# Probabilities times values in 32-column output blocks, three buffers of stacked halves, and shifted matrices through DRAM

### Which function is being tuned?

```python
# 1. autocorrelation attention: circular correlation of q and k by FFT, the mean over heads,
#    top 11 delays, softmax of them, v rolled by each delay and summed
x = x + xattn(layernorm(x), ctx, ctx)
# 2. inside ffn_d1, on h = layernorm(x): causal attention, 16 heads of 8
q, k = rope(n @ Wq.T), rope(latent @ Wuk.T)        # n = rmsnorm(h), latent = layernorm(n @ Wdkv.T)
attn = softmax(where(causal, q @ k.T / sqrt(8), -inf))
h = h + (attn @ v) @ Wo.T                          # v = latent @ Wuv.T
# 3. experts: argmax over 4 gates, y = W2[e] relu(W1[e] h + b1[e]) + b2[e]
x = x + h + moe(rmsnorm(h))
```

### What was edited?

The values of a head lie in a matrix 32 columns wide, zero but for the head's own eight columns and a column of ones (two heads share a block of 32), and its product goes to one of four blocks of 32 partitions of the bank, in such an order that neighbouring products go to different blocks. The weighted values come out by partition of feature; two more turns on TensorE (four transposes, VectorE's reciprocal and product by token, two transposes) bring them to the layout of the output product. `probs` gets eight buffers, and units 0 to 3 of a batch are weighed at u = 4 and 5. The stacked halves `qs` and `ks` get three buffers instead of two, and `stack` is split so that the halves of q leave ahead of the first row of maxima. The loop over steps is written out. The softmax row is written to DRAM once and the shifted matrices are read from there by two DMAs, instead of eight from SBUF. Buffers share a new `arena`, and the experts' stage has its own memory instead of that of `vst`. The two filling products ahead of the last `finish` are gone.

```diff
-RING = 4
+RING = 8
 CHUNK = 2 * (T + P)
+STACKS = 3
 UNITS = H // 2
+TILE = 32
+WEIGH = {4: (0, 1), 5: (2, 3), 6: (4,), 7: (5,)}
 MAXU = 3 * H // 4
 
...
-        vst = sb("vst", [P, 2, TT, H, P])
-        qs = sb("qs", [SROWS, 2, H, T], F16)
-        ks = sb("ks", [SROWS, 2, H, T], F16)
+        vst = sb("vst", [P, 2, TT, H, TILE])
+        qs = sb("qs", [SROWS, STACKS, H, T], F16)
+        ks = sb("ks", [SROWS, STACKS, H, T], F16)
...
+        def head_of(slot):
+
+            return 8 * (slot // 8) + 2 * (slot % 4) + slot // 4 % 2
...
+        doubled = nc.dram_tensor("doubled", (B, 2 * T), F32, kind="Internal").ap()
+
+        def shifted(par):
+
+            return bass.AP(doubled.tensor, doubled.offset + 2 * T * par + T - S + 1, [[1, S], [4 * T, PAIRS], [1, T]])
...
-        def steps(eng, first, last):
-
-            for i in range(first, 2):
-                yield i, i % 2
-            with eng.Fori(1, 3) as pair:
-                yield 2 * pair, 0
-                yield 2 * pair + 1, 1
-            for i in range(6, last + 1):
+            return 0 <= b < B
+
+        def steps(first, last):
+
+            for i in range(first, last + 1):
...
+        def stack(sp, b, n):
+
+            wait(sp, sc_pe, UNITS * (b - STACKS + 1))
+            sp.wait_ge((q_ok, k_ok)[n], b + 1)
+            for c in range(4):
+                part = c // 2 if n == 0 else c % 2
+
+                sp.dma_start((qs, ks)[n][DH * c:DH * c + DH, b % STACKS, :, :], parts[:, n, part, :]).then_inc(
+                    stack_in, 16)
...
-            for b in range(0, B, 2):
-                run = soft[b:b + 1, 193:194]
-                src = bass.AP(run.tensor, run.offset, [list(run.ap[0]), [1, S], [1, T]])
-                sp.dma_start(circ[0:S, b // 2, :], src).then_inc(circ_in[b], 16)
+            sp.dma_start(doubled, soft[:]).then_inc(doubled_out, 16)
+            sp.wait_ge(doubled_out, 16)
+            sp.dma_start(circ[0:S, :, :], shifted(0)).then_inc(circ_in[0], 16)
...
+                if has(i + 2):
+                    stack(sp, i + 2, 0)
                 if has(i + 1):
                     m_row(sp, i + 1, 1 - par, 0)
                 if has(i + 2):
-                    stack(sp, i + 2, par)
+                    stack(sp, i + 2, 1)
                 if has(i + 1):
...
+        def out_of_bank(act, b):
+
+            act.wait_ge(av_pe, UNITS * (b + 1))
+            wait(act, turned_pe, b)
+            act.activation(avs[:], AV, ACT.Copy).then_inc(av_sb, 1)
+
+        def attended(act, b):
+
+            act.wait_ge(back_pe, b + 1)
+            wait(act, fin_pe, b)
+            act.activation(attnT[:], AV[:, 0:T], ACT.Copy).then_inc(attn_ok, 1)
...
             pe.wait_ge(mask_ok, 2 * n + 2)
             if u == 0:
-                wait(pe, av_sb, b)
+                wait(pe, attn_ok, b)
                 pe.wait_ge(v_sb, b + 1)
-            for j in range(2):
-                h = 2 * u + j
-                out = weighted(b)[:, h // 8]
-                pe.matmul(out, vst[:, par, 0, h, :], probs[:, u % RING, T * j:T * j + T], start=(h % 8 == 0),
-                          stop=False, skip_group_check=True)
-                ins = pe.matmul(out[:, P:T], vst[:, par, 1, h, :], probs[:, u % RING, 2 * T + P * j:2 * T + P * j + P],
-                                start=False, stop=(h % 8 == 7), skip_group_check=True)
+            first = T * (u // 4)
+            for key, (at, n, from_) in enumerate(((0, T, 0), (P, P, 2 * T))):
+                for j in range(2):
+                    slot = 2 * u + j
+                    q = TILE * (slot % 4)
+                    ins = pe.matmul(AV[q:q + TILE, first + at:first + T], vst[:, par, key, head_of(slot), :],
+                                    probs[:, u, from_ + n * j:from_ + n * j + n], start=(slot < 4 and key == 0),
+                                    stop=(slot >= 12 and key == 1), skip_group_check=True)
             ins.then_inc(av_pe, 1)
+
+        def turn_weighted(pe, b):
+
+            pe.wait_ge(av_sb, b + 1)
+            for t in range(TT):
+                for r in range(2):
+                    at = P * (2 * t + r)
+                    ins = pe.transpose(AV[:, at:at + P], avs[:, T * r + P * t:T * r + P * t + P], ident[:])
+            ins.then_inc(turned_pe, 1)
+
+        def turn_back(pe, b):
+
+            pe.wait_ge(nat_ok, b + 1)
+            for t in range(TT):
+                ins = pe.transpose(AV[:, P * t:P * t + P], nat[:, P * t:P * t + P], ident[:])
+            ins.then_inc(back_pe, 1)
...
-                    if u >= 2 and has(i):
-                        weigh(pe, i, par, u - 2)
+                    if u in WEIGH and has(i):
+                        for unit in WEIGH[u]:
+                            weigh(pe, i, par, unit)
...
-                        keep_warm(WARM_FINISH)
+                        turn_weighted(pe, i - 1)
+                        turn_back(pe, i - 1)
...
+                    if u == 2 and has(i - 1) and has(i):
+                        turn_weighted(pe, i - 1)
+                    if u == 3 and has(i - 1) and has(i):
+                        turn_back(pe, i - 1)
...
-        def sums_inverse(dve, b, c):
-
-            dve.wait_ge(av_sb, b + 1 if c < 2 or has(b + 1) else b + 2)
-            dve.reciprocal(rec[:, P * c:P * c + P], avs[P // 2:P, P * c:P * c + P]).then_inc(rec_ok, 1)
-
-        def normalize(dve, b, c):
-
-            dve.wait_ge(rec_ok, 4 * b + c + 1)
-            wait(dve, fin_pe, b)
-            n, at = c // 2, P * (c % 2)
-            dve.tensor_tensor(attnT[64 * n:64 * n + 64, at:at + P], avs[0:P // 2, P * c:P * c + P],
-                              rec[:, P * c:P * c + P], ALU.mult).then_inc(attn_ok, 1)
+        def normalize(dve, b):
+
+            dve.wait_ge(turned_pe, b + 1)
+            wait(dve, nat_ok, b)
+            of = AV.rearrange("p (n c) -> p n c", c=TILE)
+            dve.reciprocal(rec[:].rearrange("p (n g) -> p n g", g=2), of[:, :, 2 * DH:2 * DH + 2]).then_inc(rec_ok, 1)
+            dve.wait_ge(rec_ok, b + 1)
+            dve.tensor_tensor(nat[:].rearrange("p (n g d) -> p n g d", g=2, d=DH),
+                              of[:, :, 0:2 * DH].rearrange("p n (g d) -> p n g d", g=2),
+                              rec[:].rearrange("p (n g d) -> p n g d", g=2, d=1).broadcast_to([P, H, 2, DH]),
+                              ALU.mult).then_inc(nat_ok, 1)
```

More of the change, by code:

```diff
@@ L25 @@
 WARM_MAXIMA = 2
-WARM_FINISH = 2
 WARM_EXPERTS = 6
@@ L74, in build @@
         X = sb("X", [P, NT, D])
-        XB = sb("XB", [P, NT, D])
+        arena = sb("arena", [P, 3 * NT * D])
+        XB = arena[:, 0:NT * D].rearrange("p (n d) -> p n d", d=D)
         XN = sb("XN", [P, NT, D])
@@ L90, in build @@
         flat = sb("flat", [P, T])
-        kd = sb("kd", [P, 4, 512])
-        prod = sb("prod", [P, 4, 512])
+        kd = arena[:, NT * D:2 * NT * D].rearrange("p (n c) -> p n c", n=4)
+        prod = arena[:, 2 * NT * D:3 * NT * D].rearrange("p (n c) -> p n c", n=4)
         cross = sb("cross", [P, 2, PAIRS, 2])
@@ L98, in build @@
         tot = sb("tot", [B, 4])
-        circ = sb("circ", [P, PAIRS, T])
+        circ = arena[:, NT * D:NT * D + PAIRS * T].rearrange("p (n t) -> p n t", n=PAIRS)
         def tiles(a, par, g):
@@ L107, in build @@
         identb = sb("identb", [P, P], BF16)
-        ones16 = sb("ones16", [P, 2 * H * T // P], F16)
+        ones16 = sb("ones16", [P, STACKS * H * T // P], F16)
         causal = sb("causal", [P, 4, P], BF16)
@@ L126, in build @@
         latT = sb("latT", [L, T])
-        vst = sb("vst", [P, 2, TT, H, P])
-        qs = sb("qs", [SROWS, 2, H, T], F16)
-        ks = sb("ks", [SROWS, 2, H, T], F16)
+        vst = sb("vst", [P, 2, TT, H, TILE])
+        qs = sb("qs", [SROWS, STACKS, H, T], F16)
+        ks = sb("ks", [SROWS, STACKS, H, T], F16)
         mx = sb("mx", [P, 2, TT, H])
         mneg = sb("mneg", [H // 2, 2, T], F16)
-        probs = sb("probs", [P, RING, CHUNK])
+        probs = arena[:, 0:RING * CHUNK].rearrange("p (n c) -> p n c", n=RING)
         avs = sb("avs", [P, 2 * T])
-        rec = sb("rec", [P // 2, 2 * T])
+        rec = sb("rec", [P, 2 * H])
+        nat = sb("nat", [P, T])
         attnT = sb("attnT", [P, T])
@@ L140, in build, with pairs_of @@
         AV = PS[:, 6, :]
-        def blocks(a, first):
-            return bass.AP(a.tensor, a.offset + first, [list(a.ap[0]), [P * H // 2, 2 * TT], [P + DH, H // 2], [1, DH]])
+        def head_of(slot):
+            return 8 * (slot // 8) + 2 * (slot % 4) + slot // 4 % 2
+        def pairs_of(a, first, apart, n):
+            return bass.AP(a.tensor, a.offset + first, [list(a.ap[0]), [2 * TILE, TT * H // 2], [apart, 2], [1, n]])
         MISC = PS[:, 7, :]
@@ L192, in build @@
         yl = sb("yl", [P, 2, P], F16)
-        late, used = vst[:].rearrange("p a t h c -> p (a t h c)"), 0
+        late, used = sb("late", [P, RING3 * (ROW + 2 * D) + 2 * HK * P]), 0
         def view(*shape):
@@ L231, in build @@
```

(79 more changed lines are left out.)

26 lines of the change are left out of this document (3 added, 23 removed).

### What did one profiled run look like?

How to read it: one execution, slowest core, us unless ns; L and a number is a source line. 1 busy time by engine, 2 the same in 40 slices (tenths; PEclk the granted TensorE clock), 3 DMA queues, 4 the chain that set the end, 5 groups by cost and what they waited for, 6 DMA issues and landing times. The chain is left out here.

```text
span 371.4 us, 7044 instructions
## 1 busy us (share of the span) xinstructions
PE 313.9 (85%) x1909; PEld 217.9 (59%) x1910; DVE 213.3 (57%) x597; ACT 122.3 (33%) x290; POOL 163.9 (44%) x342
## 2 busy tenths in 40 slices
PE   1778634579999999999999999999999974888884
PEld 1523323243567776767767676776776852378883
DVE  3868222326526586597596696696663675165552
ACT  1022002221323353543634543634425421143330
POOL 8598010201223333624724734635326374146664
PEclk9999955565559999999999999999999997899998
DMA  8900472110200100200200201201100011333210
GB/s 275 346 1 1 17 34 50 28 28 0 60 0 0 47 13 2 57 2 17 74 0 31 57 0 40 46 0 52 36 0 29 3 39 62 100 88 87 85 52 18
DMA packets 18584, 17.43 MB, mean 47 GB/s; under 512 B 2168, under 2 KB 16504, under 8 KB 18432
## 3 DMA queue, kind: packets, MB, share of 16 engines
q1 hardware_dynamic: 15136, 9.01, 11.0%
q10 hardware_dynamic: 2048, 4.96, 5.3%
q0 software_dynamic: 1376, 3.16, 2.6%
HBM read 8.25 MB, written 4.27 MB: 34 GB/s over the span
## 5 line engine op out<-in xcount | busy, mean ns | idle before, releaser
L580 POOL TENSOR_SCALAR_AFFINE_SELECT probs<-probs 128x256 f32<-128x256 f32 x128 | 50.4, 417 | 109.3 <-ACT probs L491 108.9
L756 PE MATMUL PS<-probs,vst 128*128 128x256 f32 x256 | 82.1, 403 | 1.6 <-POOL probs L580 1.3
L491 ACT ACTIVATE probs<-PS 128x768 f32<-128x768 f32 x64 | 51.7, 810 | 87.0 <-PE PS L742 87.0
L1130 DVE TENSOR_REDUCE mx<-PS 128x2 f32<-128x512 f32 x64 | 42.5, 683 | 20.6 <-PE PS L777 19.9
L758 PEld LDWEIGHTS PS<-probs,vst 128*128 128x128 f32 x256 | 49.8, 194 | 7.0
L758 PE MATMUL PS<-probs,vst 128*128 128x128 f32 x256 | 50.0, 278 | 0.0
L756 PEld LDWEIGHTS PS<-probs,vst 128*128 128x128 f32 x256 | 39.6, 195 | 6.0 <-POOL probs L580 1.5
L1115 DVE RECIPROCAL rec<-avs 64x128 f32<-64x128 f32 x32 | 30.1, 945 | 12.1 <-ACT avs L508 9.8
L1133 DVE TENSOR_REDUCE mx<-PS 128x4 f32<-128x512 f32 x32 | 22.0, 689 | 22.2 <-PE PS L784 22.0
L1053 PE MATMUL PS<-second,vst 128*128 x152 | 32.2, 300 | 0.7 <-ACT vst L556 0.7
L775 PE MATMUL PS<-ks,qs 32*128 32x256 f16 x128 | 26.5, 289 | 2.9 <-DMA ks<-parts 2.8
(11 more groups left out here) (204 smaller groups left out, 558.8 us busy)
## 6 DMA issues: line engine op xcount, KB each, us to landing
vst<-sorted_rows SPq DMA_DIRECT2D x19, 128.5 KB, 2.1
qs<-parts SPq DMA_DIRECT2D x32, 64.0 KB
ks<-parts SPq DMA_DIRECT2D x32, 64.0 KB
w<-pack ACTq DMA_DIRECT2D x1, 1040.5 KB, 10.0
X<-x SPq DMA_DIRECT2D x4, 256.0 KB, 8.8
second<-pack ACTq DMA_DIRECT2D x4, 256.0 KB, 10.7
w<-pack ACTq DMA_DIRECT2D x1, 674.0 KB, 7.8
sorted_rows<-blank SPq DMA_DIRECT2D x5, 128.5 KB, 3.9
```

The lines of the kernel that those rows point to most:

```text
L491: act.activation(probs[:, u % RING, :], EX[u % 2][:, 0:CHUNK], ACT.Exp, scale=SCALE).then_inc(exp_ok, 1)
L580: pool.affine_select(out=blocks, in_=blocks, compare_op=ALU.is_ge, fill=0.0, base=0, pattern=[[0, 2], [1, P]], channel_multiplier=-1).then ...
L756: pe.matmul(out, vst[:, par, 0, h, :], probs[:, u % RING, T * j:T * j + T], start=(h % 8 == 0), stop=False, skip_group_check=True)
L1130: dve.tensor_reduce(mx[:, par, 1, 4 * g + 2 * r:4 * g + 2 * r + 2], bank.rearrange("p (h k) -> p h k", h=2), AX_X, ALU.max).then_inc(max_o ...
```

### How fast was the old version?

| | before |
|---|---|
| median of 3 runs | 372.05 us |
| the profiled execution's own time | 373.54 us |
| its span in the trace | 371.4 us |
| TensorE matmul busy | 313.9 us (85%) |
| VectorE busy | 213.3 us (57%) |
| ScalarE busy | 122.3 us (33%) |
| GpSimd busy | 163.9 us (44%) |

### What happened to the run time?

The edit cost 11.3% of the run time.

The changed kernel takes 415.49 us (median of 4 runs, 412.79 to 420.12) against 372.04 us (4 runs, 371.63 to 373.88). The ratio is 1.1133 with a 95% interval of 1.1058 to 1.1208: 11% slower, where a gain of 12% was forecast. The profiled execution's span is 414.2 us, and its mean granted clock is 0.658 where it was 0.905. The ratio leaves out executions over 1.5% above the fastest of their kernel, here the one of 420.12 us.

A forecast was written before the change was run, and what follows sets the result against it. The prediction took TensorE to bound the attention, busy for 59.2 of 60 us. From 372 us it took 43 (attention) and 4 (shifted matrices) and added 2 (last turns): about 327 us, 80% range 312 to 346.

The forecast's parts named there:

- already small: In the step loop: the written-out loop and the third buffer take away waits called already small; no size given.
- The strongest way to the other side: In the attention's weighing: blocks do not overlap, transposes add 1.6 us per batch, about 381 us; slower by over 1%: 0.06.
- the durations at the full clock: In the attention: TensorE is busy 59.2 of 60 us at the full clock; no change of clock was forecast.
- Weighing: In the attention on TensorE: neighbouring products in different blocks overlap, gain about 2.7, 12 us per batch become 4.5.
- The step was to fall by 5 us: In the attention, per batch: TensorE 19 us, VectorE 14 us, with some waiting about 20 us, 5 less than before.
- The shifted matrices through DRAM: Ahead of the attention: one write and two reads of DRAM take about 7.5 us instead of 11.6, 4 us less.
- The attention's gain: Over the attention's eight batches: 43 us saved, with the first and last batch profiting less in full.
- The six transposes: In the attention on TensorE: they add about 1.6 us per batch, as two float32 matmuls each.
- The serial turns of the last batch: At the end of the attention: they give back 2 us.

### Why was the prediction wrong?

The prediction was 327 us, 312 to 346, with the time per batch falling from 25 to 20 us; the kernel took 415.5, against 372.0 before.

**The main cause.** The kernel is slower because TensorE, made faster in one place, runs into a wait for the stacked keys of the next batch (`ks<-parts`, up to 3.6 us a step). It leaves that wait at 1.2 GHz instead of 2.4, and mostly stays there for the whole step and longer: after the four waits that it reached at the full clock (3.2, 1.5, 3.6 and 1.6 us) it ran at half the clock for about 34, 10, 109 and 61 us, and the mean granted clock of the execution fell from 0.905 to 0.658. With the wait alone taken away (row maxima from halves that had long arrived) the kernel took 326.8 to 357.0 us, median 337.8: 13.7 us of waiting gone, 78 us of time. With four useless products put ahead of the wait it took 359.8, and with the same products behind it 390.3.

**The step that failed** is the sentence of the prediction that called the waits "already small" and took them for something the change could only lessen. The 0.3 us that TensorE waited for the keys before meant that the chain from their rotation to their arrival, 9.7 us, was covered by other work but for those 0.3. Four of the eight units of weighing (the products of two heads' probabilities with the values, 1.5 us each) lay in that cover. The change made three of them 0.78 us long and moved the fourth behind the wait, 3.7 us less cover, and 3.2 and 3.6 us of idle time appeared in the two steps that ran at the full clock up to the wait. All this could be read from the timeline before. The strongest way to the other side, as the prediction put it, was that blocks would not overlap (381 us); it was the wrong rival. The overlap came, and opened the gap further: with the four products of a unit one after the other (409.0 us) the waits at the full clock were 1.9 to 2.5 us, and with them side by side up to 3.6.

**The step that was never taken** is the clock. The prediction took the durations at the full clock for granted, though the trace before showed 0.50 from 48 to 75 us, after TensorE had stood idle through 44 to 48 us, and again from 84 to 108 us, inside the attention. The section "HAM oscillation — how this bites in real kernels" of the page "TensorE: Matmul & The Clock Gate" of the Trainium skill describes a kernel whose waits for DMA between groups of products return the gate to the low clock each time. The traces agree: a fall to 0.50 comes with each wait of 1.5 to 3.6 us for `ks` that TensorE reached at the full clock, four times in the changed kernel and six times in the one whose units' products go one after the other.

**What was right.** Weighing was to fall from 12 to 4.5 us per batch; at the full clock a pair of units takes 0.80 us and a single one 0.78, so 2 x 0.80 + 4 x 0.78 = 4.7. The section "Key Properties" of the page "TensorEngine Tiling (Array Packing)" of the Trainium skill says that tiles of the array work in parallel, weights and products alike; eight products in 0.80 us side by side against 2.3 us with four at a time in one block agree with it. The step was to fall by 5 us, from 25 to 20; with the wait gone it fell by 5.1, from 26.6 to 21.5. That the two agree so closely is in part luck, as the terms below were off both ways.

**What was mis-sized.** The shifted matrices through DRAM were put at 4 us saved, 7.5 us in place of 11.6; the time until the first row maxima became 11.3 us shorter (81.1 to 69.8 us; 8.2 to 9.8 in the five others with the same edit). For the 7.5 us no row stood; it was 6.2 us from the issue of the write to the products (38.47 to 44.68). And before it was not 11.6 but 20.4 us: I had taken the products at 51.05 us for the last that waited on the matrices, but eight more records waited until 55.99 us and eight until 59.81.

```profile
59.81 1.24 PE L959 MATMUL PS<-kqv,circ 64*128 64x128 f32 x8 [2.58 <-DMA circ<-soft]
```

After, the write and the two reads are issued in sequence and no product waits for them after 44.68:

```profile
38.47 0.37 SPq L368 DMA_DIRECT2D doubled<-soft  x1
39.97 0.69 SPq L370 DMA_DIRECT2D arena<-doubled  x1
39.97 0.71 ACTq L481 DMA_DIRECT2D arena<-doubled  x1
...
44.68 5.09 PE L967 MATMUL PS<-kqv,arena 64*128 64x128 f32 x32 [2.07 <-DMA arena<-doubled]
```

The attention's gain was put too high in turn. Its 43 us were a wrong sum to begin with: eight batches at 5 us are 40, less what the first and last give up. With the wait gone the gain was 37.4 us (231.4 to 194.0): 20.4 in the four middle steps, 17 in all the rest. The six transposes were put at 1.6 us a batch and took 0.9 (139.04 to 139.57 and 141.86 to 142.18 us in that kernel). The serial turns of the last batch were to cost 2 us; from the end of the last weighing to the last output product it took 3.0 us before (303.69 to 306.70) and 3.8 with the wait gone (255.43 to 259.23), so 0.8. In the trace of the kernel without the wait 9.5 us went in front and 37.4 in the attention, and the part behind it grew by 1.4, from a span of 371.4 to 325.9 us. So the total of the forecast, 327 us, comes out without the wait and its clock, with terms that missed by up to 6 us and cancelled.

**What stays open.** Why the clock comes back so late. With the four products of a unit one after the other in one block it was back 9 to 12 us after each wait; with side-by-side products it came back after 34 us and after 11 us, but also stayed at half from 188 to 290 us, though TensorE was busy for 95.9 of 100 us; with four wide float32 products (128x512) behind the wait it was back within 6 us of each of five waits. So the products that follow may matter for the way back up; no run isolates that, and most of the loss lies there. Open too are one spell at half clock in each of the two kernels with such filling products, with no wait over 0.4 us ahead of it, and the executions of 347.7 and 357.0 us without the wait: idle time brings the clock down, but it is not all that does.

### What carries over to other kernels?

A wait of a few tenths of a microsecond in a tuned pipeline can be the end of a chain without slack, as it was here: before making the engine that covers it faster, add up how much of the covered time the change removes, and expect the difference as idle time. On TensorE price that idle time with what follows it at half the clock: here 13.7 us of waiting for `ks` went with a loss of about 78 us, by medians. If the chain can't start earlier, even useless products ahead of the wait can pay (359.8 us against 415.5), and behind it they pay less (390.3).

### What did the runs show of the hardware?

- Float32 products of 128 rows to different blocks of 32 output columns overlap: 8 products (4 of 256 columns, 4 of 128) over four blocks took 0.80 us at the full clock, and 4 products over two blocks 0.78 us, twice as long per product. In both, each block gets one product of 256 columns and one of 128.
- Narrower matrices alone gain little: four products of a unit one after the other in one block of 32 columns took 1.4 us, against 1.5 us with 128-column matrices. Two such units in a row, in different blocks, took 2.3 us, as the second starts beside the first.
- The clock fell from 1.00 to 0.50 with waits as short as 1.5 us (TensorE idle up to 157.76 us in the changed kernel; the wait before 298.02 us was 1.6). It also fell twice with no wait over 0.4 us ahead, in the two kernels with filling products (about 179 and 187 us).
- A busy TensorE does not mean that the clock returns: 95.89 us busy in 100 us at a granted clock of 0.50, in the changed kernel. The section "What's actually happening" of the page "TensorE: Matmul & The Clock Gate" of the Trainium skill says that activity releases the gate; in this trace the busy share of the profile alone does not tell whether the clock returns.
- A reciprocal of 128 x 32 took 0.36 us, against 0.95 us for one of 64 x 128 before: twice the partitions, but a quarter of the columns.
